# Expert loop of a mixture-of-experts layer: the first product made transposed, from weights that VectorE copies to a fixed place

## The edit

`hidden` now takes the weights as the stationary operand and the transposed rows as the moving one: sixteen records of 128 columns instead of four of 512, and the product comes out transposed, with features on the partitions, so `gelu` reads it straight from `ps_h`. `hturn`, `hidden_copy` and the buffer `h` are gone. The weights of the tile's expert are first copied by VectorE from `w1_sb` to `stage`, a buffer with two slots and fixed addresses (`stage_weights`), for every tile. VectorE does `stage_weights(t+1)` where it did `hidden_copy(t+1)`. Each stage copy waits until the `hidden` that used its slot is done; each `hidden` waits for its stage copy. TensorE loads the owner's number into a register for `output` just before it, not two turns earlier.

```diff
-        h = loop[:, 1536:2560].rearrange("p (s n) -> p s n", s=2)
-        gT = loop[:, 2560:3584].rearrange("p (s f n) -> p s f n", s=2, f=FT)
+        stage = m.sb("stage", [P, 2, KD, FF])
+        gT = loop[:, 1536:2560].rearrange("p (s f n) -> p s f n", s=2, f=FT)
...
-            def hidden(t, e):
+            def hidden(t):
                 s = t % 2
                 pe.wait_ge(xT_in, t + 1)
-                since(pe, h_in, t - 1)
-                for k in range(KD):
-                    mm = pe.matmul(ps_h[s][:, :], xT[:, s, k, :], w1_sb[:, bass.ds(e, 1), k, :].rearrange("p o n -> p (o n)"),
-                                   start=k == 0, stop=k == KD - 1)
-                mm.then_inc(hid_made, 1)
-
-            def hturn(t):
-                s = t % 2
-                pe.wait_ge(h_in, t + 1)
+                pe.wait_ge(staged, t + 1)
                 since(pe, gelued, t - 1)
                 for f in range(FT):
-                    mm = pe.transpose(ps_g[s][:, f * P:(f + 1) * P], h[:, s, f * P:(f + 1) * P], ident[:, :])
-                mm.then_inc(hturned, 1)
+                    at = slice(f * P, (f + 1) * P)
+                    for k in range(KD):
+                        mm = pe.matmul(ps_h[s][:, at], stage[:, s, k, at], xT[:, s, k, :], start=k == 0, stop=k == KD - 1)
+                mm.then_inc(hid_made, 1)
...
             for t in range(-2, SLOT_TILES + 1):
                 if 0 <= t + 2 < SLOT_TILES:
                     xturn(t + 2)
                 if 0 <= t + 1 < SLOT_TILES:
-                    expert[t + 1] = pe.value_load(owner[0:1, t + 1:t + 2], min_val=0, max_val=EXPERTS - 1)
-                    hidden(t + 1, expert[t + 1])
-                if 0 <= t < SLOT_TILES:
-                    hturn(t)
+                    hidden(t + 1)
                 if 0 <= t - 1:
-                    output(t - 1, expert.pop(t - 1))
+                    output(t - 1, pe.value_load(owner[0:1, t - 1:t], min_val=0, max_val=EXPERTS - 1))
...
             def gelu(t):
                 s = t % 2
-                act.wait_ge(hturned, t + 1)
+                act.wait_ge(hid_made, t + 1)
                 since(act, out_made, t - 1)
                 e = act.value_load(owner[0:1, t:t + 1], min_val=0, max_val=EXPERTS - 1)
                 for f in range(FT):
-                    ins = act.activation(gT[:, s, f, :], ps_g[s][:, f * P:(f + 1) * P], ACT.Gelu,
+                    ins = act.activation(gT[:, s, f, :], ps_h[s][:, f * P:(f + 1) * P], ACT.Gelu,
                                          bias=b1_sb[:, bass.ds(e, 1), f])
...
-            def hidden_copy(t):
-                s = t % 2
-                dve.wait_ge(hid_made, t + 1)
-                since(dve, hturned, t - 1)
-                dve.tensor_copy(h[:, s, :], ps_h[s][:, :]).then_inc(h_in, 1)
+            def stage_weights(t):
+
+                since(dve, hid_made, t - 1)
+                e = dve.value_load(owner[0:1, t:t + 1], min_val=0, max_val=EXPERTS - 1)
+                dve.tensor_copy(stage[:, t % 2, :, :], w1_sb[:, bass.ds(e, 1), :, :].rearrange("p o k n -> p (o k) n")).then_inc(staged, 1)
...
             dve.wait_ge(owners, 1)
+            dve.wait_ge(R.w1_in, 16 * R.w1_loads)
             dve.wait_ge(divided, CHUNKS)
             dve.wait_ge(mla_made, TILES // 2)
             for t in range(-1, SLOT_TILES + 1):
                 if t + 1 < SLOT_TILES:
-                    hidden_copy(t + 1)
+                    stage_weights(t + 1)
                 if t - 1 >= 0:
                     output_copy(t - 1)
```

More of the change, by code:

```diff
@@ L995, in phase_moe @@
         scattered = [m.sem(f"scattered{n}") for n in range(Y_SLOTS)]
-        xturned, xT_in, hid_made, h_in = m.sem("xturned"), m.sem("xT_in"), m.sem("hid_made"), m.sem("h_in")
-        hturned, gelued, out_made, y_in = m.sem("hturned"), m.sem("gelued"), m.sem("out_made"), m.sem("y_in")
+        xturned, xT_in, hid_made, staged = m.sem("xturned"), m.sem("xT_in"), m.sem("hid_made"), m.sem("staged")
+        gelued, out_made, y_in = m.sem("gelued"), m.sem("out_made"), m.sem("y_in")
         Y_in = [m.sem(f"Y_in{n}") for n in range(CHUNKS)]
@@ L1157, in _ @@
             pe.wait_ge(owners, 1)
-            expert = {}
             for t in range(-2, SLOT_TILES + 1):
```

## The computation

```python
        probs = jax.nn.softmax(mla_out @ router_w + router_b, axis=-1)
        topw, topi = jax.lax.top_k(probs, TOPK)                      # 2 of 8 experts
        topw = topw / (topw.sum(-1, keepdims=True) + 1e-08)
        combine = jnp.sum(jax.nn.one_hot(topi, E, dtype=probs.dtype) * topw[..., None], axis=-2)
        h1 = jnp.einsum('bsd,edf->ebsf', mla_out, w1) + b1[:, None, None, :]   # 256 -> 512
        h1 = jax.nn.gelu(h1, approximate=False)
        h2 = jnp.einsum('ebsf,efd->ebsd', h1, w2) + b2[:, None, None, :]       # 512 -> 256
        moe_out = jnp.einsum('bse,ebsd->bsd', combine, h2)
        return hs + 0.3 * moe_out
```

## Where the time went without the edit

| what | value |
|---|---|
| time, median of 3 runs | 1099.87 us (1096.47 to 1100.01) |
| the profiled execution | 1100.99 us, span 1097.7 us, mean granted clock 0.878 |
| busy, whole span | TensorE 847.4 us (77%), weight loads 474.7, VectorE 729.2, ScalarE 562.9, GpSimd 235.4 |
| the expert loop | output copies from 582.2 to 733.8 us, 39 of them |
| stretch 580 to 640 us | TensorE busy 60.00 us, VectorE 16.06, ScalarE 26.01, GpSimd 27.46; granted clock 1.00 |
| stretch 640 to 700 us | TensorE busy 60.00 us, VectorE 16.33, ScalarE 25.62, GpSimd 29.37; granted clock 1.00 |

### Its profile

One profiled execution on the slowest core, in us unless ns is written; L12 is line 12 of the kernel. 1 busy time (PEld: TensorE's weight loads), 2 busy tenths in 40 slices (PEclk: granted clock), 3 DMA queues, 4 the chain that ended last, 5 costly groups with the idle time before them and its releaser, 6 DMA issues. The chain is left out here.

```text
span 1097.7 us, 17000 instructions
## 1 busy us (share of the span) xinstructions
PE 847.4 (77%) x5775; PEld 474.7 (43%) x5775; DVE 729.2 (66%) x1136; ACT 562.9 (51%) x1151; POOL 235.4 (21%) x271
## 2 busy tenths in 40 slices
PE   6899683699999999996569999971799993414455
PEld 4688551122222222222436766641578872101343
DVE  4478556999999999960352222217577764577996
ACT  0433221399999999997014444420355553424344
POOL 6143330000000000000024444420144343250000
PEclk9999886599999999999579999995799997666678
DMA  5000013001010001411841212215300000000001
GB/s 172 1 0 0 1 58 107 24 17 35 20 30 25 27 29 26 121 45 46 258 134 54 67 64 64 63 37 196 103 2 0 0 1 1 0 0 0 10 29 39
DMA packets 42264, 52.28 MB, mean 48 GB/s; under 512 B 7504, under 2 KB 33360, under 8 KB 42064
## 3 DMA queue, kind: packets, MB, share of 16 engines
q1 hardware_dynamic: 38448, 41.12, 12.4%
q0 software_dynamic: 3744, 10.23, 3.0%
HBM read 37.37 MB, written 13.76 MB: 47 GB/s over the span
## 5 line engine op out<-in xcount | busy, mean ns | idle before, releaser
L825 DVE TENSOR_REDUCE att_mh<-att_ps_m 128x2 f32<-128x1024 f32 x256 | 295.0, 1220 | 16.5 <-PE att_ps_m L753 16.3
L879 ACT ACTIVATE att_e<-att_ps_s 128x512 f32<-128x512 f32 x512 | 277.0, 597 | 19.4 <-PE att_ps_s L772 11.3
L788 PE MATMUL att_ps_o<-att_e,attn_v 128*32 128x256 f32 x2048 | 163.6, 392 | 6.7 <-ACT att_o L867 6.7
L753 PE MATMUL att_ps_m<-attn_k,attn_q 48*128 48x512 bf16 x512 | 104.5, 405 | 23.6 <-PEq L54 11.8
L772 PE MATMUL att_ps_s<-attn_q,attn_k 51*128 51x512 bf16 x512 | 101.3, 392 | 9.0 <-ACT att_e L879 8.0
L788 PEld LDWEIGHTS att_ps_o<-att_e,attn_v 128*32 128x32 f32 x2048 | 41.2, 108 | 111.1 <-issue 54.5
L1201 ACT ACTIVATE moe_mla<-moe_ps_g,rw_b 128x128 f32<-128x128 f32 x156 | 44.6, 368 | 79.7 <-PE moe_ps_g L1143 79.7
L1134 PE MATMUL moe_ps_h<-rw_w,moe_mla 128*128 x156 | 75.2, 605 | 0.4 <-ACT moe_mla L1192 0.4
L772 PEld LDWEIGHTS att_ps_s<-attn_q,attn_k 51*128 51x128 bf16 x512 | 25.0, 93 | 116.5 <-ACT att_e L879 109.7
L1151 PE MATMUL moe_ps_y<-moe_w,moe_mla 128*128 x312 | 74.0, 380 | 1.3 <-ACT moe_mla L1201 1.3
L1336 DVE TENSOR_TENSOR moe_num<-moe_ps_y,rw_b 128x256 f32<-128x256 f32 x39 | 16.6, 425 | 87.1 <-PE moe_ps_y L1151 83.2
(11 more groups left out here) (259 smaller groups left out, 1480.1 us busy)
## 6 DMA issues: line engine op xcount, KB each, us to landing
rw_w<-w_dram SPq DMA_DIRECT2D x8, 512.0 KB, 4.5
moe_w<-w_dram SPq DMA_DIRECT2D x8, 512.0 KB
rw_w<-moe_results SPq DMA_DIRECT2D x8, 512.0 KB, 7.5
qk_parts<-qkv_part SPq DMA_DIRECT2D x8, 384.0 KB, 3.4
X<-x_dram SPq DMA_DIRECT2D x1, 2048.0 KB, 10.8
moe_rows<-moe_mla SPq DMA_DIRECT2D x4, 512.0 KB, 2.9
out_dram<-X SPq DMA_DIRECT2D x8, 256.0 KB, 2.1
attn_q<-qk_parts SPq DMA_DIRECT2D x32, 48.0 KB
```

The costliest lines, as they stand in the source:

```text
L753: mm = pe.matmul(ps_m[:, i % 2, side, :], q[rows, s, c, t * P:(t + 1) * P], k[rows, g, c, half * 512:(half + 1) * 512], start=True, stop=True)
L788: mm = pe.matmul(ps_o[32 * j:32 * (j + 1), at], v[:, s // 2 % SLOTS, w, j, :], e[:, u % E_SLOTS, j, at], start=w == part == 0, stop=w == U ...
L825: dve.tensor_reduce(mh[:, s % 2, half, :, c, t], ps_m[:, i % 2, :, :], AX.X, ALU.max).then_inc(item_read, 1)
L879: act.activation(e[:, u % E_SLOTS, j, :], ps_s[:, n % BANKS, :], ACT.Exp).then_inc(step_read, 1)
```

## Measured

Run time went up by 9.0%.

The changed kernel took 1197.34 us (median of 4 runs, 1194.5 to 1201.55) against 1099.91 us before: 1.0897 times the time, with a 95% interval of 1.0857 to 1.0938, so 97 us slower. The forecast was 1181 us, in 1158 to 1222.

What follows compares the result with a forecast made beforehand. TensorE was taken as the bound at 4.11 us per row tile; the chain of VectorE waits, stage copy, hidden and output summed to 6.2 us, 2.1 more, 81 us over 38 turns: 1181 us, 8 in 10 between 1158 and 1222.

Steps and rivals of the forecast that it cites:

- this chain: Expert loop: VectorE's stage copy follows the output copy, which waits for output; next hidden needs that stage; slower, chance 0.93.
- the relay: TensorE and VectorE taking turns in each row tile: 6.2 us against 4.11, 81 us more over 38 turns.
- the clock: TensorE gaps of over 2 us may lower the granted clock; no size given, only stretching the range's upper side.
- The copy: VectorE's added 128x1024 stage copy per tile: taken as 0.9 us, between 0.65 (two elements at once) and 1.2.
- the change without its order: TensorE per tile: four transposes removed (0.4 to 0.6 us), hidden unchanged at 1.92 us; alone gives back about 0.5 us.
- The way to the other side: Stage copy ready before xturn ends, TensorE gapless, transposes' 0.5 us times 39 come off: 1080 us; chance of faster 0.05.

## Afterwards

### Why the prediction was right, and what it sized wrongly

**The cause.** In each turn TensorE makes `xturn` (the transposes of the rows), `hidden` (the product with w1) and `output` (the product with w2). The stage copy's place in VectorE's program makes TensorE and VectorE take turns. It stands behind the output copy, the output copy waits for the output product, which is the last thing TensorE does in its turn, and TensorE's next hidden product waits for the stage copy. With nothing changed but the stage copy issued one turn earlier, the kernel took 1084.69 us instead of 1197.34. So 112.7 us hang on that order. The prediction named this chain, and the direction, and 1197 us lies inside its range of 1158 to 1222. That its 1181 us came within 16 us is in part luck, for two terms missed in opposite ways: it put 38 turns of 2.12 us on the relay, 81 us, where the trace has 36 turns at 1.99 us more than before, 72 us; and it put nothing in the sum for the clock, which took about 26 us in the loop.

**The relay, link by link.** The prediction summed 6.2 us per turn; turns at the full clock took 6.10 us. The total is closer than its links, for the copy was put 0.21 us too long and the two waits of VectorE and TensorE around it 0.14 us too short:

| link | predicted, us | measured, us |
|---|---|---|
| end of output to start of the output copy | 0.78 | 0.77 |
| from there to the start of the stage copy | 0.7 | 0.79 (0.42 of output copy, 0.35 to 0.37 until the next) |
| stage copy | 0.9 (between 0.65 and 1.2) | 0.69 |
| end of the copy to hidden | 0.05 | 0.10 |
| hidden, start to start of output | 1.9 | 1.86 |
| output | 1.9 | 1.89 |

The copy was in doubt. The operation it was priced from, a scaling from SBUF to SBUF in the kernel before, took 2.235 us for 2048 elements, 1.09 ns for one; for 1024 that makes 1.12 us, not the 1.2 that the prediction took as its upper bound. The stage copy took 0.694 us for 1024 and 0.294 us for 256 elements, (694 - 294) / 768 = 0.52 ns for one: twice the pace. The Trainium skill, "VectorE: DVE Perf Modes", section "What auto-detection actually checks", says that the engine takes a mode of two elements at once when the single source and the destination are in SBUF and their outermost dimensions are both even or equal; the stage copies (2 x 512 and 2 x 128 elements per partition, 0.52 ns for one) agree with it. The 2048-wide operation, a one-source one on float32 as well, does not show that pace, so here the measurement of each operation decides.

**The term that was too small: the clock.** The prediction left the granted clock to the upper side of its range, so its term in the sum was zero. It belonged in the sum. With gaps of 2.13 us the clock read 0.89 instead of 1.00: 16 of 36 turns ran their sixteen-record product, or part of it, at the lower level and took about 7.73 us, as against 6.10; in one such turn the granted clock was 0.54 over the product, in the full-speed turn behind it 1.00. Over the 36 turns that is 246.2 - 36 x 6.10 = 26.6 us. A run in which 14 idle transposes filled most of each gap, with the relay left alone, had a granted clock of 1.00 up to the last of these turns and took 1176.4 us, 21 us less. So about 21 us of the loss go with the slow clock, net of what the idle transposes cost and of one slow turn that was left. The remaining 78 us (1176.4 - 1098.4, the kernel before as timed beside that run) are in the main the relay itself, 36 x (6.10 - 4.11) = 72 us; the rest, some 6 us, is partly that one slow turn (1.6 us) and a first output copy that comes 1.1 us later than in the kernel before (583.3 against 582.2). The Trainium skill, "TensorE: Matmul & The Clock Gate", in "What's actually happening", says that TensorE has two clock levels, set by how busy it has been; the run with the filled gaps agrees: with more TensorE work the granted clock rose from 0.89 to 1.00.

**What the removal was worth.** The prediction took the change without its order at about 0.5 us per tile, from 0.60 us of transposes, and hidden as unchanged. With the stage copy ahead and TensorE without a gap, a turn took 3.73 us against 4.11: 0.38 us. Both terms missed a little. The four transposes of the hidden product, which the change removed, read as 0.60 us, held TensorE for 0.43 us from their start to that of output (644.46 to 644.89 in the kernel before), for the records overlap. And hidden, from its start to the start of the next product, took 1.72 us as four records of 512 columns (642.74 to 644.46) and 1.78 us as sixteen of 128 (645.09 to 646.87 with the copy ahead).

```profile
642.74 1.88 PE L1134 MATMUL moe_ps_h<-rw_w,moe_mla 128*128 x4
...
644.46 0.60 PE L1143 MATMUL moe_ps_g<-ident,moe_mla 128*128 128x128 f32 x4
...
644.89 1.89 PE L1151 MATMUL moe_ps_y<-moe_w,moe_mla 128*128 x8
```

So the product without transposes is worth having: with the stage copy a turn earlier the kernel is 1.1% faster than before (ratio 0.9894, 0.986 to 0.9928).

**Not the copy's work.** When the stage copy was cut to a quarter, the turns at the full clock became shorter by 0.40 us, the time cut from the copy (5.70 against 6.10 us), about 14 us of the loss. That kernel took 1160.5 us, a further 22 us less: the gap went from 2.13 to about 1.73 us and all but two of the slow turns vanished, and those two came behind gaps of 2.12 and 2.10 us. So a small cut in a wait paid more than its length, by way of the clock. VectorE was busy for 10 of 60 us in the changed kernel, and for 18 of 60 in the faster one with the copy ahead: its work was never the limit, only its place in the program.

**The way to the other side.** The prediction's rival was that the stage copy would be ready before xturn ends, with 1080 us. The condition did not hold, for TensorE waited in each turn; where it was made to hold, by the earlier copy, the time was 1084.7 us.

### What to carry to other kernels

When work moves to an engine that has time to spare, do not ask how busy that engine is but what its program waits for just ahead of the new instruction: a copy behind a wait for the consumer's last product can never run ahead, however many buffer slots it has. Walk one turn of both programs and see whether the two waits close a ring; if they do, issue the producer one turn earlier. And when a change opens gaps on a full TensorE, put the clock into the sum itself: here it was 21 us of 97 by the run with the filled gaps, and about 26 by the turns of the trace.

### What the runs showed of the hardware

- The same sixteen-record product took 2.02 us at the full clock and 3.27 to 3.65 us in the slow turns; a slow turn came every second or third time and not always, although the gap ahead was 2.1 us in 34 turns and 2.5 us in the other two.
- Adding 1.69 us of idle transposes per turn made the kernel 21 us faster.
- A VectorE operation whose address comes from a freshly loaded register starts 0.35 us after the end of the one ahead, and the one that first waits for TensorE 0.77 us after its product ends. In the kernel before, VectorE's copy of the hidden product, which loads no register, started 0.04 us after that product ended (644.62 to 644.66). In a turn of 6.10 us neither engine computes for 1.0 us: 0.55 us from the end of xturn to the output copy, 0.37 us until the stage copy and 0.10 us until hidden.

```profile
644.66 0.69 DVE L1329 COPY moe_mla<-moe_ps_h 128x512 f32<-128x512 f32 x1 [0.77 <-PE moe_ps_h L1134]
```

- In the kernel with the earlier copy, two of GpSimd's scatters began 0.08 and 0.15 us after the start of a stage copy; they took 1.48 and 1.41 us instead of 0.99. Six others began 0.00 to 0.03 us after a copy's start; they took their 0.99 us, and the copy 0.72 to 0.76 us instead of 0.69. Where the scatter began 0.06 to 0.08 us ahead of the copy, both took their usual time. No wait of TensorE came of it, and whether one operation is the reason for the other's delay was not tested.

```profile
594.55 0.69 DVE L1319 COPY moe_stage<-rw_w 128x1024 f32 x1 [0.36 <-issue]
594.63 1.48 POOL L1051 DMA_INDIRECT moe_results<-moe_num,moe_scatter_at  x1 [0.94 <-DVE moe_num L1326]
```
